# A fused attention and six-layer local transformer on eight cores: one-hop move of probabilities, Newton steps on GpSimd, weight loads on ScalarE's queue, filler products and a new order

### What is the reference?

```python
h = layernorm(x) * (1 + ca) + sa              # first block: full attention, 16 heads of 8
x = x + ga * attention(h)
h = layernorm(x) * (1 + cb) + sb
for i in range(6):                            # DEPTH
    # local attention, 16 heads of 64, windows of 32 tokens (each also looks at the window before)
    q, k, v = split(shift_tokens(h) @ Wqkv[i])
    q = l2norm(q) * q_scale[i];  k = l2norm(k) * k_scale[i]
    q = q*cos*scale + rotate_half(q)*sin*scale;  k = k*cos/scale + rotate_half(k)*sin/scale
    sim = where(mask, -big, 8.0 * q @ k.T);  p = softmax(sim)
    h = (p @ v) @ Wo[i] + h
    xn = layernorm(shift_tokens(h)) * g + b   # feed-forward, inner size 341
    a, gate = split(xn @ W1[i] + b1)
    h = (a * gelu(gate)) @ W2[i] + b2 + h
x = x + gb * h
```

### What was edited?

The move copies `pt` straight into `pxT` in four DMAs, with no scratch in DRAM, and `pxT` isn't cleared any more. It holds the keys of two windows by partition halves, and apply multiplies by 64 key rows at a time, after the first half `s_` has landed. To that end windows have another order in the partitions of the scores. Apply draws on the pair of banks of the scores, through a ring of one pair. The Newton step of the norms goes to GpSimd (seven instructions, the last two of them for queries and low parts). The loads of weights are split by use, with a semaphore each, and ScalarE issues them. Gelu, up and down pass their three chunks on one by one. The tables of places give way to a literal order of steps of each engine; a dot in TensorE's is a filler product of 256 columns ahead of the next step, into the bank that this step is about to write (it takes the place of the earlier idle products of `IDLE_A` within "peaks").

```diff
+WARM = 256
+PAIRS, BANKS_B = (3,), (5, 6, 7)
+ORDER = dict(
+    tensor=(
...
+        "kiqlk.minkolipkjk..jklklqkl..mnorr...prr..qst.rurvrwv.rxswtxr.r.uxrvrwsvyt.xw...uvyxwzvyAxw.....ByCDzE.A"
+        "ryr.ByrrCzsADtEB.rurvCDrwvE.rxswtxr.r.uxrvrwsvyt.xw...uvyxwzvyAxw.....ByCDzE.Aryr.ByrrCzsADtEB.rurvCDrwv"
...
+def order(engine):
+
+    left = {kind: iter(steps_of(kind, engine)) for kind in KINDS}
+    return [next(left[kind]) for kind in map(KIND_OF.get, ORDER[engine].replace(".", ""))]
...
-    pxT = sb(ctx, "pxT", [P, 2, 2, 2, HU, WIN])
+    pxT = sb(ctx, "pxT", [P, 2, 2, HU, WIN])
...
+    bank_p = Ring([psum[:, b:b + 2, 0:MU * 2 * WIN] for b in PAIRS], sem("s_p_filled"),
+                  {by: sem(f"s_p_emptied_{by}") for by in ("dve", "act")})
...
+        if step[0] in ("scores", "apply"):
+            bank_p.fill(*step)
...
+            if warm.get(step):
+                pe.wait_ge(s_small, 16)
+                into = bk[:, 0, :] if kind in ("scores", "apply") else bk
+                for _ in range(warm[step]):
+                    engine.matmul(into[:, 0:WARM], ident, small[:, 0:WARM], start=True, stop=True, skip_group_check=True)
...
-                for j in range(MU):
-                    for s_ in range(2):
-                        for hp in range(2):
-                            v_ = v1[:, n % 4, 2 * j + hp, :] if s_ else v0[:, n % 2, 2 * j + hp, :]
-                            m = engine.matmul(bk[64 * hp:64 * hp + 64, (2 * j + s_) * 64:(2 * j + s_) * 64 + 64], v_,
-                                              pxT[:, n % 2, s_, :, MU * hp + j, :], start=True, stop=True)
+                for s_ in range(2):
+                    if not s_:
+                        pe.wait_ge(s_v0z, 2 * (n // 2 // ST) + n % 2 + 1)
+                        pe.wait_ge(*v0_loaded(n))
+                    pe.wait_ge(s_pxT[n % 2][s_], 32 * (n // 2 + 1))
+                    for j, w_, hp in itertools.product(range(MU), range(2), range(2)):
+                        keys = slice(2 * WIN * w_, 2 * WIN * (w_ + 1))
+                        v_ = v1[keys, n % 4, 2 * j + hp, :] if s_ else v0[keys, n % 2, 2 * j + hp, :]
+                        m = engine.matmul(bk[DH * hp:DH * (hp + 1), w_, (2 * j + s_) * WIN:(2 * j + s_ + 1) * WIN], v_,
+                                          pxT[keys, n % 2, s_, MU * hp + j, :], start=True, stop=True)
...
-                dve.wait_ge(*bank_b.empty("gate", f))
                 dve.wait_ge(*bank_b.full(*step))
                 for c, (_, n) in enumerate(DI_CHUNKS):
+                    dve.wait_ge(*((s_gelu_part, (NC - 1) * f + c + 1) if c < NC - 1 else bank_b.empty("gate", f)))
...
+            elif kind == "load":
+
+                l, = k
+                i, w = divmod(l, 3)
+                if i >= 2:
+                    last = (i - 1) * ST - 1
+                    if w < 2:
+                        act.wait_ge(s_heads, 4 * last + 3 + w)
+                    else:
+                        act.wait_ge(*bank_b.full("values", 2 * last + 1))
+                engine.dma_start(wqkv[:, i % 2, w, :], a["wqkv"][i][:, w * INNER:(w + 1) * INNER]).then_inc(s_wqkv[i % 2][w], 16)
...
+            elif kind == "norm_parts":
...
+                pool.wait_ge(s_y0, f + 1)
+                engine.tensor_tensor(rn_t, rn_y, rn_y, ALU.mult).then_inc(s_newton, 1)
+                pool.wait_ge(s_newton, done + 1)
+                engine.tensor_tensor(rn_t, rn_t, rn_x, ALU.mult).then_inc(s_newton, 1)
+                pool.wait_ge(s_newton, done + 2)
+                engine.tensor_scalar(rn_t, rn_t, -0.5, 1.5, ALU.mult, ALU.add).then_inc(s_newton, 1)
+                pool.wait_ge(s_newton, done + 3)
+                engine.tensor_tensor(r_k, t_k, y_k, ALU.mult).then_inc(s_newton, 1)
+                if f:
+                    pool.wait_ge(*bank_n.full("norm_rows", f - 1))
+                pool.wait_ge(s_newton, done + 4)
+                engine.tensor_copy(r_hi.bitcast(F32R), r_k).then_inc(s_newton, 1)
+                pool.wait_ge(s_newton, done + 5)
+                engine.tensor_tensor(r_lo, r_k, r_hi, ALU.subtract).then_inc(s_parts, 1)
+                engine.tensor_tensor(rqs[:, f % 4, :, :].rearrange("p h (r m) -> p m h r", m=MU), t_q, y_q, ALU.mult).then_inc(s_qnorm, 1)
...
                 if n >= 2:
-                    sp.wait_ge(s_pxT[n % 2], 32 * (n // 2))
+                    sp.wait_ge(*bank_p.full("apply", n - 2))
                 sp.wait_ge(s_pt, n + 1)
-                engine.dma_start(scratch[n % 2], pt[:, n % 2, :, :, :].rearrange("p b k q -> p (b k q)")).then_inc(s_moved[n % 2], 16)
-            elif kind == "fetch":
-                n, = k
-                if n >= 2:
-                    sp.wait_ge(*bank_b.full("apply", n - 2))
-                else:
-                    sp.wait_ge(s_pxT_clear, 1)
-                sp.wait_ge(s_moved[n % 2], 16 * (n // 2 + 1))
-                for w_ in range(2):
-                    src = scratch[n % 2, 64 * w_:64 * w_ + 64, :].rearrange("(h c) (b x) -> (c b) h x", h=2, b=2)
-                    engine.dma_start(pxT[64 * w_:64 * w_ + 64, n % 2, :, w_, :, :].rearrange("p h k q -> p h (k q)"),
-                                     src).then_inc(s_pxT[n % 2], 16)
+                for s_, b in itertools.product(range(2), range(2)):
+                    engine.dma_start(pxT[b::2, n % 2, s_, :, :].rearrange("p k q -> p (k q)"),
+                                     pt[2 * WIN * s_:2 * WIN * (s_ + 1), n % 2, b, :, :].rearrange("p k q -> p (k q)")).then_inc(s_pxT[n % 2][s_], 16)
```

More of the change, by code:

```diff
@@ L148 @@
-TAILS = ("peaks", "divide", "oT", "proj", "norm2", "rT")
+TAILS = ("peaks", "divide", "oT", "proj", "norm2", "rT")
+PAIRS, BANKS_B = (3,), (5, 6, 7)
+KINDS_A = ("idle", "silu", "mod", "gates", "norm", "normed", "hT", "ct", "rope", "qk", "parts", "v", "pack", "maxima",
+           "peaks", "exps", "weighted", "outputs", "divide", "oT", "proj", "norm2", "tokens", "normed2", "rT")
+KINDS = dict(
+    idle="a", mod="b", hT="c", ct="d", rope="e", v="f", gates="g", pack="h", maxima="i", peaks="j", exps="k",
+    weighted="l", divide="m", oT="n", proj="o", norm2="p", rT="q", heads="r", square_sums="s", norms="t",
+    norm_rows="u", scale="v", scores="w", values="x", apply="y", product="z", token_major="A",
+    feature_major="B", gate="C", up="D", down="E", write_out="F", silu="G", norm="H", normed="I", qk="J",
+    parts="K", normed2="L", prob_sums="M", blocks="N", statistics="O", scaled="P", load="Q", outputs="R",
+    load_after="S", tokens="T", fill="U", clear="V", rotate="W", norm_parts="X", weigh="Y", load_constants="Z",
+    swap="0", move="1",)
@@ new lines @@
+KIND_OF = {letter: kind for kind, letter in KINDS.items()}
+HALVES = ('apply', 'blocks', 'move', 'prob_sums', 'scale', 'scores', 'values', 'weigh')
+IN_TURN = {
+    "idle": dict(tensor=[(k,) for k in range(15)]),
+    "rope": dict(tensor=((1, 2), (1, 1), (1, 0), (0, 2), (0, 0), (0, 1)), vector=((1, 1), (1, 2), (1, 0), (0, 1),
+            (0, 2), (0, 0))),
+    "qk": dict(vector=((1,), (0,))),
+    "parts": dict(vector=((1,), (0,)), scalar=((1,), (0,))),
+    "pack": dict(tensor=((1, 0), (1, 1), (0, 0), (1, 3), (0, 1), (1, 2), (0, 2), (0, 3)), scalar=((1, 0), (1, 1),
+            (0, 0), (1, 3), (0, 1), (1, 2), (0, 2), (0, 3))),
+}
@@ new lines, in steps_of @@
+def steps_of(kind, engine):
+    if kind in IN_TURN:
+        return [(kind,) + step for step in IN_TURN[kind].get(engine, ())]
+    if kind in ("maxima", "exps"):
+        return [(kind, u, k) for u in range(NUA) for k in range(AG // 2 if engine == "tensor" else AG)]
+    if kind in ("peaks", "weighted"):
+        return [(kind, u) for u in range(NUA)]
+    if kind in ("outputs", "divide", "oT", "proj", "norm2", "tokens", "normed2", "rT"):
+        return [(kind, t) for t in range(ST)]
+    if kind in ("silu", "mod", "gates", "norm", "normed", "hT", "ct", "v", "fill", "clear", "clear_probs", "load_constants"):
+        return [(kind,)]
+    if kind in ("load", "load_after"):
+        return [(kind, i) for i in range(3 * DEPTH)]
+    if kind == "write_out":
+        return [(kind, f) for f in range(NCH - ST, NCH)]
+    if kind == "swap":
+        return [(kind, h) for h in range(0, 4 * NCH, 2)]
+    if (kind, engine) == ("values", "gpsimd"):
+        return [(kind, n) for n in range(2 * NCH) if n // 2 % ST == 0]
+    each = 4 if kind in ("heads", "rotate") else 2 if kind in HALVES else 1
+    return [(kind, k) for k in range(each * NCH)]
@@ L151, in pair, with idle_before @@
+def order(engine):
+    left = {kind: iter(steps_of(kind, engine)) for kind in KINDS}
+    return [next(left[kind]) for kind in map(KIND_OF.get, ORDER[engine].replace(".", ""))]
+def idle_before():
+    found, left, n = {}, {kind: iter(steps_of(kind, "tensor")) for kind in KINDS}, 0
+    for letter in ORDER["tensor"]:
+        if letter == ".":
+            n += 1
+        else:
+            step = next(left[KIND_OF[letter]])
+            found[step], n = n, 0
+    return found
 def pair(step):
```

(89 more changed lines are left out.)

180 lines of the change are left out of this document (68 added, 112 removed).

### What does the profiler show before the change?

How to read it: one execution, slowest core, us unless ns; L and a number is a source line. 1 busy time by engine, 2 the same in 40 slices (tenths; PEclk the granted TensorE clock), 3 DMA queues, 4 the chain that set the end, 5 groups by cost and what they waited for, 6 DMA issues and landing times.

```text
span 502.2 us, 15101 instructions; the slowest of 8 cores (483.0 to 502.2 us)
## 1 busy us (share of the span) xinstructions
PE 422.0 (84%) x6350; PEld 328.5 (65%) x6350; DVE 355.1 (71%) x810; ACT 210.6 (42%) x426; POOL 187.1 (37%) x196
## 2 busy tenths in 40 slices
PE   6999988787889887897979898798897989988684
PEld 4447665665568674785756787567775668766573
DVE  2558771479676996766787679886699756997543
ACT  1146564344344633543423455334463344533321
POOL 3000000156542464604465325573257532565400
PEclk9999875589899998997888999899999889989897
DMA  6960000123453564444354536545276442244520
GB/s 183 296 204 3 2 1 1 42 86 134 132 174 101 210 204 147 138 135 169 127 180 133 173 110 222 194 139 160 69 253 215 131 147 88 87 140 141 158 60 16
DMA packets 43503, 66.61 MB, mean 133 GB/s; under 512 B 4590, under 2 KB 22892, under 8 KB 42668
## 3 DMA queue, kind: packets, MB, share of 16 engines
q1 hardware_dynamic: 42860, 64.63, 39.2%
q10 hardware_dynamic: 576, 1.02, 0.7%
HBM read 28.48 MB, written 9.63 MB: 76 GB/s over the span
## 4 chain that ended last, share of the span: by engine, by line
PE 23%; DVE 17%; issue 6%; DMA 5%; SPq 3%; ACT 2%; POOL 1%; DVEq 0%; ACTq 0%; POOLq 0%
DVE turned L933 5%; PE psum L767 5%; PE psum L741 4%; PE psum L668 4%; DMA v<-v 3%; PE psum L751 3%; PE psum L726 2%; PE psum L677 2%; DMA pxT<-scratch 2%; DVE r_in L1045 2%; DVE smax L981 1%; PE psum L704 1%; SPq L1363 1%; DVE pt L996 1%; DVE sdiff L984 1%
## 5 line engine op out<-in xcount | busy, mean ns | idle before, releaser
L933 DVE SCALAR_TENSOR_TENSOR turned<-psum,small,tabs 128x512 f32<-128x512 f32 x144 | 100.6, 740 | 17.1 <-ACT sq L1164 16.9
L668 PE MATMUL psum<-r_in,wqkv 128*128 128x128 f32 x576 | 84.8, 295 | 8.1 <-DVE turned L933 4.5
L668 PEld LDWEIGHTS psum<-r_in,wqkv 128*128 128x128 f32 x576 | 75.3, 204 | 21.0 <-DVE r_in L1045 8.7
L1283 POOL TENSOR_TENSOR qT<-turned,swapped 128x512 f32<-128x512 f32 x36 | 46.6, 1294 | 69.7 <-DMA swapped<-turned 69.7
L1164 ACT ACTIVATE sq<-psum 128x512 f32<-128x512 f32 x72 | 42.8, 594 | 54.7 <-PE psum L668 54.2
L1290 POOL TENSOR_TENSOR sdiff<-sdiff,rqs 128x512 f32<-128x512 f32 x36 | 37.6, 1045 | 73.7 <-DVE sdiff L984 73.7
L741 PE MATMUL psum<-pxT,v 128*64 128x64 f32 x1152 | 45.1, 237 | 17.3 <-DMA v<-v 8.6
L741 PEld LDWEIGHTS psum<-pxT,v 128*64 128x64 f32 x1152 | 40.4, 149 | 25.6 <-issue 13.5
L1283 POOL TENSOR_TENSOR keys_raw<-turned,swapped 128x512 f32<-128x512 f32 x36 | 45.9, 1274 | 0.0
L1295 POOL TENSOR_TENSOR px<-px,rd 128x512 f32<-128x512 f32 x36 | 37.8, 1049 | 16.3 <-DVE rd L990 15.9
L677 PE MATMUL psum<-wqkv,r_in 128*128 128x512 f32 x72 | 39.6, 647 | 0.0
(11 more groups left out here) (149 smaller groups left out, 722.6 us busy)
## 6 DMA issues: line engine op xcount, KB each, us to landing
swapped<-turned SPq DMA_DIRECT2D x72, 256.0 KB, 2.5
wqkv<-in_wqkv SPq DMA_DIRECT2D x6, 1536.0 KB, 7.1
scratch<-pt SPq DMA_DIRECT2D x36, 256.0 KB, 2.3
pxT<-scratch SPq DMA_DIRECT2D x72, 128.0 KB, 2.8
v<-v SPq DMA_DIRECT2D x36, 192.0 KB, 2.7
wo<-in_wo SPq DMA_DIRECT2D x6, 512.0 KB
w<-in_w SPq DMA_DIRECT2D x6, 341.0 KB
v<-v SPq DMA_DIRECT2D x24, 64.0 KB, 2.0
```

The lines of the kernel that those rows point to most:

```text
L668: m = engine.matmul(bank(h % 2)[:, m_ * P:(m_ + 1) * P], wqkv[:, i % 2, which, c0:c0 + P], shifted(r_in, t), start=True, stop=True)
L933: engine.scalar_tensor_tensor(out=turned[:, h % NROT, part, :, :], in0=x_, scalar=vec(("ks" if which else "qs", i)), in1=tab, op0=ALU.mult ...
L1283: engine.tensor_tensor(into, turned[:, h % NROT, 0, :, :], swapped[:, h % NSWAP, :, :], ALU.add).then_inc(s_rot, 1)
```

### How long did it take before?

| | before |
|---|---|
| timed runs, median (lowest to highest) | 506.99 us (503.23 to 515.51) |
| profiled execution: span of its slowest core (cores 483.0 to 502.2) | 502.2 us |
| TensorE matmul busy, slowest core | 422.0 us, 84% |
| VectorE busy | 355.1 us, 71% |
| ScalarE busy | 210.6 us, 42% |
| GpSimd busy | 187.1 us, 37% |
| granted TensorE clock, die medians | 0.934, 0.946 |
| DMA moved | 66.61 MB |

### Faster or slower?

Change in run time: +5.0%.

| | before | after |
|---|---|---|
| timed runs, median (lowest to highest) | 506.99 us (496.04 to 515.51, 5 runs) | 527.24 us (522.52 to 532.57, 5 runs) |
| ratio after to before, faster runs alone, 95% interval | | 1.050 (1.034 to 1.066) |
| spans of the cores, profiled execution | 483.0 to 502.2 us | 497.0 to 520.7 us |
| granted TensorE clock, die medians | 0.934, 0.946 | 0.933, 0.932 |
| first attention: last weight load of "exps" (median core) | 76.7 us | 93.4 us |

The kernel became slower, by 5% with the faster runs alone and by 4% with the medians of all (runs on eight cores fall into a faster and a slower state, and the ratio compares the faster ones).

What follows compares the result with a forecast made beforehand. Bound: neither an engine alone nor latency alone; three tiles in flight wait for each other through SyncE's one queue. Gains 3 + 2 + 1 minus 2 give 4 us a layer, 24 from 507: 483; predicted 484, 466 to 504 (8 in 10).

Steps and rivals of the forecast that it cites:

- the sum: Layers: 3 (move) + 2 (clock) + 1 (VectorE and queue) - 2 (losses) = 4 us a layer, 24 in all.
- the weights leave SyncE's queue: Layers: weight loads leave SyncE's one queue; a gain, counted together with VectorE as 1 us a layer.
- VectorE's relief: Layers: VectorE loses the Newton step, 4.8 us a layer, mostly not on the path; 1 us together with the queue.
- The step of the move: Move of probabilities in the layers: one hop takes 2 to 3 us off a move, some 2 to 3 off a layer.
- The fillers: Layers: about 15 products, 8 us a layer, fit TensorE's 9 us of idle; the lifted clock gives about 2 us.
- The rival of the prediction: Layers: fillers and shared banks sit before real work, hop's gain hidden: 518 us; slower by over 2% had chance 0.09.
- The Newton steps: Layers: the same steps are slower on Pool, perhaps 1 us more of latency a tile.
- The shared pair of banks: Layers: scores and apply share one pair of banks, which costs perhaps 1 us.

### Why was the prediction wrong?

**The main causes, outright.** The kernel went from 506.99 to 527.24 us for two reasons, and each was shown alone. First, the new order of the first attention: put by itself into the kernel before, it made 509.9 us into 527.47, with the end of the first attention at 95.0 in place of 76.7 us. Second, the weight loads spread over ScalarE's own queue: with the old order of the first attention kept, 516.94 us with the loads on ScalarE's queue (513.86 of the kernel before beside it) became 487.46 us (beside 509.9) when they went back to SyncE, and the layers 322.0 in place of 343.0 us. The second cancelled all that the one-hop move and the rest had gained, and 7 us more (layers 344.1 against 336.9 before, medians of the cores); the first came on top. With the whole change kept and only the loads given back to SyncE the layers took 323.0 us and the kernel 505.71, where the kernel before took 510.24 beside it: no difference that the runs show.

**The step that failed first: the sum had no term for the first attention.** It counted "4 us a layer, 24 in all", though the change gives new orders to all steps, those of the first 77 us included. On a core that kept full clock nearly throughout, that stage ended 7 us later. The weight loads of "exps" on core 1 before and on core 0 after (first to last start):

```profile
L616 PEld LDWEIGHTS psum<-q3m,k x192: 181/186/187, 32.5 to 74.4; 32*128 32x128 f32 x192
```

```profile
L567 PEld LDWEIGHTS psum<-q3m,k x192: 181/187/333, 32.4 to 81.3; 32*128 32x128 f32 x192
```

They begin together. Between them TensorE runs more that nobody needs. Idle products and fillers in that stretch, core 0 after (32 to 82 us), then core 1 before (32 to 75 us):

```profile
L476 PE MATMUL psum<-idle 128*128 128x384 f32 x10 | 4.5, 528 | 0.0
...
L498 PE MATMUL psum<-small 128*128 128x256 f32 x12 | 3.9, 422 | 0.0
```

```profile
L532 PE MATMUL psum<-idle 128*128 128x256 f32 (+2 forms) x12 | 3.8, 405 | 0.0
```

8.4 in place of 3.8 us. All of TensorE in the stage, core 0 after and core 1 before (PE, PEld, DVE, ACT, POOL busy, granted clock, DMA):

```profile
32.40:81.30 48.90, 45.45 (x638) 32.44 (x637) 33.65 (x70) 28.59 (x56) 2.33 (x9) 0.97 0.27 77
```

```profile
32.50:74.40 41.90, 37.08 (x627) 27.82 (x626) 32.96 (x69) 28.29 (x56) 2.43 (x10) 1.00 0.01 4
```

TensorE is busy for 8.4 us more and idle for 1.4 less, so the other 2 to 3 us aren't waits but the same work taking longer, some of it in a dip of this core's clock to 0.72 (60 to 66 us). The other 10 us or so of the median core are the clock. Core 1 after, in stretches of 6 us, and core 1 before:

```profile
30.00:36.00 6.00, 4.68 (x34) 2.79 (x34) 4.23 (x8) 2.43 (x5) 0.00 (x0) 1.00 0.01 3
36.00:42.00 6.00, 6.00 (x24) 2.87 (x22) 3.37 (x6) 1.82 (x4) 0.00 (x0) 0.52 0.01 1
42.00:48.00 6.00, 5.87 (x55) 4.06 (x53) 2.04 (x5) 1.75 (x4) 0.00 (x0) 0.50 0.64 175
```

```profile
30.00:36.00 6.00, 5.36 (x37) 3.40 (x36) 4.53 (x9) 2.90 (x6) 0.00 (x0) 1.00 0.24 74
36.00:42.00 6.00, 5.65 (x109) 4.48 (x108) 5.10 (x9) 3.88 (x9) 0.00 (x0) 1.00 0.02 4
```

After, the clock falls from 2.4 to 1.2 GHz at some 36 us, behind a stretch in which TensorE was busy for 4.68 of 6 us, and the next 6 us hold 24 instructions of TensorE in place of 109 (of another mix). Over the stage the median core had a clock of 0.825 in place of 0.99. That this comes with the new order is shown (0.80 with that order alone in the kernel before, 0.895 with the old order in the kernel after). Why it falls on one core and not on another with the same list isn't settled: before, five cores kept 0.98 or more in this stage and three had 0.75 to 0.90; in the kernel after with the loads on SyncE, three kept 0.98 and three had 0.70 to 0.73.

**The step "the weights leave SyncE's queue" had the wrong sign.** The prediction had it as a small gain (1 us a layer, with VectorE's relief) and saw only the issues. The transfers still meet the move. In the kernel after, 512 KB of Wqkv, 512 KB of Wo and pieces of W2 were issued within 4 us around the four issues of a move, and the chain waited 6.5 us for its landing, with 2.4 us in the median. That traffic is the cause, and not ScalarE's issues and waits: with every load still issued there but those of the third layer on shrunk to 8 numbers, the layers took 323.2 us. Nor is a second queue as such at fault: with the full loads on ScalarE's queue but bunched at the places that SyncE had used, they took 327.5 us. The 5.5 us from there to 322.0 weren't taken apart. The Trainium skill, page "DMA: Bandwidth & Descriptors", section "Queues, rings and completion order", has the queues of SyncE and ScalarE as rings on the same 16 DMA engines, which take turns between them. By that rule a load on another queue takes its share from a move in flight; the landings of 5 to 6.5 us on the chain agree, with at most 4.8 us on any core's chain once the loads stood elsewhere in time.

**The step of the move was right, and its gain was hidden.** Forecast were 2 to 3 us off a move. Paired from the timelines of all cores, the time from the end of the transpose into `pt` to ScalarE's copy behind apply was 10.6 us on average before, 8.2 after, and 7.0 with the loads back on SyncE and the old first attention (288 pairs each): 2.4 and 3.5 us less. So a move did get shorter by what was forecast, even beside the loads, and yet the layers didn't. What differs is the share of the chain that waits for moves: before (150 to 480 us, slowest core) the fetch of a move is 2.9% of it and the store under 2%, after (170 to 500 us) the landing is 16.1% and its issues 10.5%. Whether the new order of the layers or the shared banks put the moves on the chain isn't shown, as neither was run alone; that the landings among the loads are what costs there is. With the loads back on SyncE the layers are 14.9 us shorter than before (322.0 against 336.9), 2.6 us for each of the 5.7 layers between the first and the last write, where 4 were forecast.

**The fillers** were put at 8 us a layer, to fall into idle time and to give 2 us by the clock. That cost was right. Each product stands in the trace as two instructions; core 3 after, 230 to 440 us (busy us, mean ns of one instruction):

```profile
L498 PE MATMUL psum<-small 128*128 128x256 f32 x102 | 28.8, 401 | 0.0
```

That is 0.56 us a product and 8.3 us for each of the 3.5 layers in this stretch. In the layers they were neutral: 343.2 us without and 344.1 with them, at a clock of 0.91 and 0.965. TensorE was busy for 17.2 us more with them, where the 85 products of that stage would be 48 us by this row, so by this estimate the higher clock took back some 30 us. Beside the kernel before, whose layers had 0.955, it gave next to nothing. While a landing on the chain sets the pace, a TensorE with less to do only waits longer (45.7 us idle in the layers without fillers, 29.4 with). What they give once the landings are short wasn't tried; the clock there was 0.99. The rival of the prediction, 518 us by fillers ahead of real work, so had the right side, and the hidden gain of the move right too, but the wrong reason.

**The Newton steps** were put at 1 us more of latency a tile on GpSimd. From the timeline of VectorE in the kernel before (core 1), the first and the last of the six for one tile, with nothing between them:

```profile
316.56 0.18 DVE L950 SCALAR_TENSOR_TENSOR rq<-rq 128x32 f32<-128x32 f32 x1
...
317.43 0.18 DVE L964 TENSOR_TENSOR rn<-rn_k,rn 128x16 f32<-128x16 f32 x1
```

and from that of GpSimd in the kernel after (core 3), the first and the last of the seven:

```profile
270.81 0.24 POOL L1256 TENSOR_TENSOR rq<-rq 128x32 f32<-128x32 f32 x1 [1.79 <-ACT rq L1138]
...
272.87 0.23 POOL L1269 TENSOR_TENSOR rqs<-rq 128x16 f32<-128x16 f32 x1
```

1.1 us from end to end on VectorE, 2.3 here on GpSimd, so undisturbed steps are slower there. But on VectorE they also waited behind other work: from the end of the guess on ScalarE to the end of the low parts it was 1.9 us on average before and 2.0 after (54 tiles each, cores 1, 3 and 5). The term was too large, but on the losing side of the sum, and small. What VectorE's relief gave wasn't shown: with these steps put back on VectorE the layers took 375.0 in place of 343.0 us, in an order that had no place for them.

**The shared pair of banks** was put at 1 us: TensorE's weight loads for the masks of the scores waited 5.9 us in the whole kernel (slowest core) for ScalarE's copy behind apply, 1 us a layer. That is a wait, and not what it cost: the new order wasn't run without the sharing.

### What carries over to other kernels?

Moving transfers to another queue took their issues off SyncE here, and not their traffic off the moves: place bulk loads in time, where no short transfer on the chain is in flight, and look at the longest landing on the chain, not at the median. When a change gives a new order to everything, cut the span into stages first and put a term, with its own range, on each stage, the ones that the words of the change don't mention too. And where removing busy work only adds idle time, the bound is elsewhere: here the layers stayed within 1.2 us of 343 with and without 90 fillers.

### What did the runs show of the hardware?

A piece of 64 KB of a move landed in 2.4 us (median) in the kernel after and in 2.0 us with the loads on SyncE or bunched; the longest wait for a move on the chain of any core was 7.9 us with 512 KB loads around it and 4.8 us with the loads on SyncE. The mean granted clock of TensorE in the first attention was 0.71 to 0.83 on six of eight cores of the kernel after, 0.92 on a seventh and 0.98 on the last, with the same list of instructions on each, and 0.75 to 0.90 on three and 0.98 to 1.00 on five cores of the kernel before; without filler products it was at 0.50 from some 36 to 106 us on seven of eight cores. GpSimd's operations on 128x16 and 128x32 took 0.20 to 0.25 us, VectorE's 0.18 to 0.19 in the median.
